# Weighting and summing expert outputs: one fused VectorE instruction per token tile and expert, in place of wide multiplies and GpSimd sums

### Which function is being tuned?

```python
h = h + attention(layernorm(h))
xn = layernorm(layernorm(h)) * gamma + beta
w_full = weights of the top 2 of (xn @ Wr + br), zero for the other experts
for e in range(8):
    y_e = gelu(xn @ W1[e] + b1[e]) @ W2[e] + b2[e]
    y = y + y_e * w_full[..., e, None]
out = h + y
```

### Which lines change?

The wide multiply becomes eight instructions, for 2 experts and 4 tiles, each of which multiplies 64 columns in PSUM by a weight per row and adds the result to the tokens in place. The second expert's four wait for the first's. GpSimd's `summed`, VectorE's `combine` and the two buffers go; the store waits for the chunk's fourth weighing.

```diff
-        ybuf = late(NE // 2, CH * 2 * D)
-        ysum = sb("ysum", [P, CH * 2 * D])
...
-                sp.wait_ge(out_ready, k + 1)
+                sp.wait_ge(y_saved, k * (NE // 2) + NE // 2)
...
-            def summed(k):
-
-                if not (isinstance(k, int) and k == 0):
-                    pool.wait_ge(out_ready, k)
-                pool.wait_ge(y_saved, k * (NE // 2) + 2)
-                n_pw.add(pool.tensor_tensor(ysum[:, :], ybuf[:, 0, :], ybuf[:, 1, :], ALU.add))
-                pool.wait_ge(y_saved, k * (NE // 2) + 4)
-                t = n_pw.add(pool.tensor_tensor(ybuf[:, 2, :], ybuf[:, 2, :], ybuf[:, 3, :], ALU.add))
-                pool.wait_ge(pw, t)
-                t = n_pw.add(pool.tensor_tensor(ysum[:, :], ysum[:, :], ybuf[:, 2, :], ALU.add))
-                pool.wait_ge(pw, t)
-                s4 = ysum[:, :].rearrange("p (t e d) -> p t e d", t=CH, e=2)
-                pool.tensor_tensor(s4[:, :, 0, :], s4[:, :, 0, :], s4[:, :, 1, :], ALU.add).then_inc(ysum_done, 1)
...
                 dve.wait_ge(y2_done, k * (NE // 2) + q + 1)
-                if q == 0 and not (isinstance(k, int) and k == 0):
-                    dve.wait_ge(ysum_done, k)
-                w = ap_of(wf[:, k % 2, 0:1, 2 * q:2 * q + 1], [[NE, CH], [1, 2], [0, D]])
-                split = lambda v: v.rearrange("p (t e d) -> p t e d", t=CH, e=2)
-                dve.tensor_tensor(split(ybuf[:, q, :]), split(PS[:, 4 + q % 2, :]), w, ALU.mult).then_inc(y_saved, 1)
-
-            def combine(k):
-                dve.wait_ge(ysum_done, k + 1)
-                h = hall[:, tiles(k), :]
-                dve.tensor_tensor(h, h, ysum[:, :].rearrange("p (t e d) -> p t e d", t=CH, e=2)[:, :, 0, :], ALU.add)\
-                    .then_inc(out_ready, 1)
+                for e in range(2):
+                    for t_ in range(CH):
+                        h = hall[:, k * CH + t_, :]
+                        c = 2 * D * t_ + D * e
+                        i = dve.scalar_tensor_tensor(h, PS[:, 4 + q % 2, c:c + D], wf[:, k % 2, t_, 2 * q + e:2 * q + e + 1],
+                                                     h, ALU.mult, ALU.add)
+                    if e == 0:
+                        after(own.add(i))
+                i.then_inc(y_saved, 1)
+                dve.wait_ge(y_saved, k * (NE // 2) + q + 1)
...
-                if has(k, 3, NCH + 2):
-                    combine(k - 3)
```

More of the change, by code:

```diff
@@ L309, in build @@
         y_saved = sem("y_saved")
-        ysum_done = sem("ysum_done")
-        out_ready = sem("out_ready")
         stored = sem("stored")
@@ L550, in turn @@
                     last_products(0)
-                if has(k, 3, NCH + 2):
-                    summed(k - 3)
                 if has(k, 0, NCH - 4):
```

### What did one profiled run look like?

The page is one execution under the profiler, slowest core; times in us unless marked ns, Lnnn a source line. Parts: engine busy times, 40 slices in busy tenths (PEclk is TensorE's granted clock), DMA queues, the critical chain, the costliest instruction groups (busy, mean ns, idle before and its releaser), DMA issues.

```text
span 417.2 us, 6878 instructions
## 1 busy us (share of the span) xinstructions
PE 315.7 (76%) x2382; PEld 187.6 (45%) x2382; DVE 258.8 (62%) x802; ACT 197.5 (47%) x424; POOL 225.5 (54%) x272
## 2 busy tenths in 40 slices
PE   2588999698615577879796979788787877787771
PEld 1257789566414353525252534435352534353320
DVE  2244455403235868788887978787977778782611
ACT  0252342466411428465564748565747253535460
POOL 2003576526576676577966746564746464625133
PEclk9999998669955879999999999999999899999997
DMA  8971432000000000000000000000000000000000
GB/s 272 427 265 32 171 104 103 8 9 2 12 13 2 13 6 7 12 3 17 11 13 0 15 0 7 8 0 13 2 14 0 14 0 13 0 14 1 13 14 13
DMA packets 7234, 17.12 MB, mean 41 GB/s; under 512 B 3360, under 2 KB 5152, under 8 KB 6560
## 3 DMA queue, kind: packets, MB, share of 16 engines
q1 hardware_dynamic: 6112, 14.04, 9.8%
q10 hardware_dynamic: 576, 2.12, 1.3%
q0 software_dynamic: 512, 0.53, 0.7%
HBM read 14.52 MB, written 2.16 MB: 40 GB/s over the span
## 4 chain that ended last, share of the span: by engine, by line
PE 53%; ACT 16%; DVE 15%; issue 6%; POOL 6%; DMA 3%; ACTq 0%; POOLq 0%; DVEq 0%
PE PS L785 47%; PE PS L1022 5%; DVE img L371 4%; ACT img L723 4%; ACT img L731 3%; POOL rt L453 2%; DMA idrows<-idb 2%; DVE img L1324 2%; ACT reg L688 2%; ACT img L715 2%; ACT sq L634 1%; DVE v L1290 1%; PE PS L986 1%; ACT z1T L641 1%; ACT zT L682 1%
## 5 line engine op out<-in xcount | busy, mean ns | idle before, releaser
L785 PE MATMUL PS<-img,cst 128*128 128x256 f32 (+1 forms) x248 | 62.0, 476 | 14.3 <-DVE img L371 13.0
L723 ACT ACTIVATE img<-PS,wts 128x512 f32<-128x512 f32 x96 | 60.4, 680 | 25.0 <-PE PS L785 24.4
L785 PE MATMUL PS<-z2T,w1g 64*128 64x512 f32 x192 | 54.5, 640 | 17.7 <-ACT img L723 17.7
L785 PEld LDWEIGHTS PS<-img,cst 128*128 128x128 f32 (+1 forms) x248 | 45.4, 202 | 31.3 <-issue 23.1
L785 PE MATMUL PS<-img,wts 128*64 128x512 f32 x192 | 51.8, 618 | 8.6 <-DVE img L1324 8.6
L1324 DVE TENSOR_TENSOR img<-PS,wf 128x512 f32<-128x512 f32 x48 | 32.8, 683 | 22.8 <-PE PS L1022 22.7
L731 ACT ACTIVATE img<-PS,wts 128x512 f32<-128x512 f32 x48 | 32.9, 686 | 27.0 <-PE PS L785 27.0
L508 POOL TENSOR_SCALAR nm<-mm 128x4 f32<-128x4 f32 x24 | 10.1, 422 | 58.6 <-DVE mm L1281 46.6
L1022 PE MATMUL PS<-cst,img 128*128 128x128 f32 x192 | 31.3, 286 | 12.0 <-ACT img L731 12.0
L1172 DVE TENSOR_REDUCE ss<-sq 128x8 f32<-128x512 f32 (+2 forms) x24 | 11.1, 462 | 44.6 <-ACT sq L634 44.4
L785 PE MATMUL PS<-mv,zT 64*128 64x384 f32 x96 | 27.9, 567 | 13.7 <-ACT reg L688 6.7
(11 more groups left out here) (139 smaller groups left out, 600.9 us busy)
## 6 DMA issues: line engine op xcount, KB each, us to landing
reg<-idrows SPq DMA_DIRECT2D x6, 960.0 KB, 4.8
img<-in_img SPq DMA_DIRECT2D x4, 1024.0 KB, 11.5
reg<-idrows ACTq DMA_DIRECT2D x2, 960.0 KB, 11.2
out<-hall SPq DMA_DIRECT2D x24, 64.0 KB, 2.0
wts<-in_wts SPq DMA_DIRECT2D x1, 1391.0 KB, 20.6
roots<-fin SPq DMA_DIRECT2D x8, 64.0 KB, 1.6
tbl<-in_tbl SPq DMA_DIRECT2D x1, 289.0 KB, 2.8
hall<-roots,tok POOLq DMA_INDIRECT x16, 2.5
```

Source lines behind the costliest of these rows:

```text
L723: act.activation(hT[:, e % NHT, :, :], PS[:, 2 + e % 2, :].rearrange("p (t n) -> p t n", t=CH), ACT.Gelu, bias=b1[:, e:e + 1]).then_inc(h_ ...
L785: return pe.matmul(out, lhsT, rhs, start=start, stop=stop, skip_group_check=True)
```

### How fast was the old version?

| | |
|---|---|
| measured time, median of 3 | 421.06 us (420.88 to 421.7) |
| profiled execution | 418.98 us |
| its span in the profile | 417.2 us |
| TensorE matmul busy | 315.7 us (76%) |
| VectorE busy | 258.8 us (62%) |
| GpSimd busy | 225.5 us (54%) |
| ScalarE busy | 197.5 us (47%) |
| share of the chain that ended last | PE 53%, ACT 16%, DVE 15%, POOL 6% |

### What was predicted before the run?

No single engine was taken to set the pace; the chain passes through TensorE, ScalarE and one stretch of VectorE. Terms +6.3, +1 and -3.3 us summed to +4 us, 425 us; the forecast was 425.5 us, range 420 to 431.

### Faster or slower?

New time over old: 1.0485, so slower.

The changed kernel takes 443.47 us (median of 4 runs, 439.04 to 446.65) against 421.38 us (median of 4, 420.88 to 422.49) for the kernel before: the ratio is 1.0485, 95% interval [1.0386, 1.0585]. The profiled execution took 441.46 us with a span of 439.6 us, 22.4 us more than before.

The account below looks back on a forecast made before the run.

Parts of the forecast that it names:

- the price of one small instruction: In each weighing on VectorE: 0.11 to 0.14 us for each of eight new instructions, 1.3 us a weighing with two drains.
- The fit: From VectorE's wide instructions, 0.69 us a weighing and 0.41 us for 256 columns: 0.07 us per 64 columns, at least 0.04 fixed.
- that risk: In the new VectorE instructions: a scalar operand each may cost more than estimated, so 425.5 us instead of the sum's 425.
- First weighing on the path in ten turns: TensorE's block of 22 matmuls starts after this weighing, released 0.63 us later in each of ten turns: +6.3 us.
- Third and fourth weighing nearly covered by what GpSimd no longer holds up: On VectorE each turn: 1.4 us added, 1.2 us back; +0.2 us in nine turns, half absorbed: +1 us.
- The shorter end: From 409.55 to 414.19, a weighing, GpSimd's sums and the addition give way to one weighing of 1.3 us: -3.3 us.

### Why was the prediction wrong?

The prediction was 425.5 us, range 420 to 431, slower. The direction was right and the size was not: 443.5 us measured.

**Main cause.** VectorE's weighing of an expert pair went from 0.69 us to 1.75 us, and this lengthens each turn (one pass of the pipeline, over a chunk of 4 tiles) in two places. TensorE's block of 22 matmuls waits for the first weighing of the chunk, because its first four matmuls write the PSUM bank that this weighing reads: +1.06 us a turn. The third and fourth weighing hold up the attention and the router maxima, which VectorE does ahead of the next first weighing: +0.87 us a turn. TensorE's idle time in front of the block went from 0.17 to 2.06 us in most middle turns.

With only the first weighing put back to a wide multiply, the kernel took 426.1 us, 15.4 us less than the changed kernel (441.5 us, the median of the three runs that the ratio uses), and 1.00 us of the idle time stayed. With all four put back, and VectorE kept as busy by a reduction behind each release, it took 424.7 us. The stretch behind the first weighing was then as short as before the change (9.96 us), and the one behind the third still long (8.45 us, before 7.62 us). So at the first weighing the late release costs the time, and at the third and fourth VectorE's occupancy does. The other 18 matmuls of the block write another bank and stand behind the first four only by the order of the program; no run tried another order.

**The step that failed: the price of one small instruction.** The prediction took 0.11 to 0.14 us for each of the eight, from the steps of wide instructions with two tensor operands, and 1.3 us for a weighing. It was 0.195 us and 1.75 us. With a constant in place of the weight the step was 0.135 us, a weighing took 1.26 us and the kernel 428.2 us. The fit was right for an instruction without a scalar read per row; such a scalar costs 0.06 us each time, eight times a weighing, and 13.3 us in all. The prediction had named that risk and allowed half a microsecond for it in the whole kernel.

The Trainium skill's Vector Engine (DVE) Microarchitecture Reference, section 5.2, gives one- and two-source operations 1.0417 ns per column and about 75 ns per instruction, by which 64 columns come to an estimated 142 ns. The run with a constant agrees (135 ns); with the weight per row the measurement, 195 ns, decides.

**First weighing on the path in ten turns: right, with a size too small.** The forecast was that the block starts 0.63 us later in each turn. It was +1.06 us (first to third weighing, 9.97 to 11.03 us). With the constant it was +0.57 us.

**Third and fourth weighing nearly covered by what GpSimd no longer holds up: wrong for the same reason.** The forecast was +1 us in the whole kernel. VectorE's product and subtraction did fall as forecast, from 1.56 and 0.77 us to 0.95 and 0.20 us. But two weighings cost 2.36 us more instead of 1.4. The wait of the attention weights for ScalarE, 0.24 us before, took up a part and was then gone, and the stretch from the third weighing to these weights grew by 0.87 us a turn. From the third weighing to TensorE's block, 14.9 of the 24.17 us of a middle turn, the chain then ran on VectorE alone, where before it passed mostly through TensorE and ScalarE. With the constant the stretch was 7.62 us, unchanged. Putting these two back to wide multiplies gave 434.2 us, 7.3 us less.

**The shorter end: about half there.** The forecast was 3.3 us less, since GpSimd's sums no longer stand behind the last weighing. The last stretch shrank from 4.64 us to one weighing (1.75 us, from 434.90 us on). But in the last turns the first and second weighing stand one behind the other on the path (412.83 to 417.38 us), so the part after the last router maxima fell only from 28.8 to 27.3 us.

**Not foreseen: slower blocks.** In the profiled execution of the changed kernel four blocks of 22 took 6.85, 6.82, 8.14 and 6.80 us, at a mean granted clock of 0.62 in the longest and 0.75 in the others. The other six took 5.16 us, at 1.00. That is 8.0 us, where the kernel before had one such block, 1.7 us: 6.3 us more. The 8.14 us block followed 3.55 us of idle TensorE. But of the blocks behind 2.06 us of idle time one was slow and four were not. And with wide multiplies and a reduction behind each, three were slow (6.81, 6.82 and 7.39 us), the longest of them behind 1.13 us of idle time. So no rule follows from these runs, and whether the change causes the slow blocks stays open.

The rest is 18.1 us over ten turns: 244.3 against 219.9 us from the first to the last router maxima, less the 6.3 us. With 0.5 us less ahead of it and 1.5 us less at the end, that makes the 22.4 us by which the profiled span grew.

### What carries over to other kernels?

Price a split by an instruction of exactly the new form: eight instructions of 64 columns with a scalar per row took 1.75 us where one of 512 columns took 0.69 us. Where TensorE waits for a PSUM bank, release it with the shortest read and do other work behind the release, as the run with wide multiplies and reductions shows. That helps only the engine that waits for the bank: work that stands behind it on VectorE still starts later (8.45 us against 7.62 us in that run). Taking work off an engine that is off the path can bring two other instructions into collision, so look at who will then start together with whom: with wide multiplies and no sums behind them, VectorE's pair of attention products started together with GpSimd's and took 3.11 us instead of 1.83 us.

### What was not expected of the hardware?

- A scalar read per row, in place of a constant, made a VectorE instruction of 64 columns 0.06 us longer (0.195 against 0.135 us per step, 275 against 216 ns for one).
- VectorE's attention products, which have two SBUF operands, wait while GpSimd does its own attention product: the pair took 3.11 us when it started with GpSimd's product and 1.83 us when that came later. The Trainium skill's GPSIMD Engine Reference, in its table of the engine, says that GpSimd's SBUF interfaces are shared with VectorE and contended by VectorE instructions with two SBUF inputs; this trace agrees. The new instruction, with one tensor in PSUM and one in SBUF, kept its 1.75 us at 302.06 while a GpSimd addition ran from 302.33 to 303.05.
- Removing 60 us of GpSimd's work (225.5 to 165.9 us busy) and VectorE's additions behind it, with the wide multiplies kept, gained nothing that could be measured: 418.0 against 418.5 us for the kernel before beside it, ratio 0.998 [0.994, 1.002].
